# Small attention products on quarters of the TensorE array, with unpadded queries and probabilities, in a four-layer graph kernel

## The chip, the cores and the metric

The kernel runs on one core of a Trainium2 chip. The time is device microseconds of one execution; a comparison uses the median of several runs. The engines are TensorE (PE, with its weight loads as PEld), VectorE (DVE), ScalarE (ACT), GpSimd (POOL) and SyncE (SP, which issues all DMAs here). Each has its own instruction list and runs it in order; they meet at semaphores.

## What is computed

128 graphs of 64 nodes with 512 features go through four residual layers, each on `h = relu(layernorm(x))`. `adj` is one 64x64 matrix for all graphs. Layers 2 and 3 have 8 heads of 64 features:

```python
# layer 0: x = x + norm_adj @ (h @ W0) + b0
# layer 1: rel = adj.T * (q @ k.T); rel /= norm(rel, rows); x = x + rel @ v
# layer 2
attn = jnp.einsum('bhnd,bhmd->bhnm', q, k) * scale
attn = jnp.where(attn_mask[None, None] == 0, -jnp.inf, attn)
attn = jax.nn.softmax(attn, axis=-1)
o = jnp.einsum('bhnm,bhmd->bhnd', attn, v)...  @ w_proj + b_proj
return o + layernorm(o)                        # added to x
# layer 3: q, k, v with biases, the same masked softmax, out = weights @ v, added to x
```

## The kernel before

The 8192 rows are cut into 16 groups of 512 rows; a group is 4 tiles `t` of 128 rows, and a tile holds two graphs of 64 rows (`b` = 0, 1). All products run in float16 with each operand split into a high and a low half: `hi*hi + hi*lo + lo*hi`, so each product is three passes. ACT writes a high half out of PSUM, DVE then the low half.

**Order of work.** Each engine's list is written out by hand in its `body(gn, gb, ga, gp)`, run for i = -1 to 17. It handles four groups at once: `gn = i+1` (its first loads and norms), `gb = i` (layers 0 and 1), `ga = i-1` (layer 2 and the start of layer 3), `gp = i-2` (the end of layer 3). The order of calls in a body is the order on that engine; there is no scheduler.

**Attention.** `query`, `key` and `value` are 128x128 weights against 512 moving columns into the three banks `bank_p`. For `scores` the queries are kept padded: `q_hi`/`q_lo` hold, for each graph and pair of heads, a 128x128 block with two 64x64 queries on its diagonal and zeros elsewhere (`clear_blocks` on POOL writes the zeros once at the start), so one matmul with 128 contraction rows gives two heads of one graph. `attend` uses probabilities `prow`, padded in the same way, turned by a DMA transpose into `pt` (`turn_weights` on SP: one transpose of 128x1024 per tile in layer 2, two of 64x1024 in layer 3). Scores and attention outputs go to two banks `bank_z`, one per tile in turn; `z_bank` waits until DVE or ACT has read the tile two places earlier. `prow` and `pt` have two buffers, so tiles 2 and 3 wait for tiles 0 and 1.

**The softmax chain** of one tile: `scores` (PE), mask add and maximum (DVE, L1107 and L1112), subtraction (POOL L1451), `exp` (ACT L776), sum and inverse (DVE L1116, L1120, L1123), scaling (POOL L1458), `weights_hi` (ACT L786), `weights_lo` (DVE L1128), transpose (SP L259 or L264), `attend` (PE L537 in layer 2, L540 in layer 3). Behind `attend`, layer 2 has `attn2_hi` (ACT L791) and `attn2_lo` (DVE L1010), then `project2`; layer 3 has `result` (DVE L1161) and the store.

All L370 matmuls come from the helper `passes`; L520 is `scores`, L458 `relation1`, L417 `adj0`.

Of the kernel before, what the change touches and what calls it, by code (L numbers as in the profile page):

```python
# [30 lines left out]
P = 128  # L31
# [11 lines left out]
def gnn_kernel(nc, x, adj, w0, b0, wq1, wk1, wv1, wqkv2, wp2, bp2, gam2, bet2,  # L43
# [15 lines left out]
    with ExitStack() as ctx:  # L59
# [39 lines left out]
        prow = sb("prow", [P, 2, 2, NJ, 2 * B2, N], F16)  # L99
        pt = sb("pt", [P, 2, 2, 2, NJ, P], F16)  # L100
        pt_pairs = [pt[:, i, :, :, :, :].rearrange("p x y j c -> p (x y j c)")
                    .rearrange("p (s j b r q) -> p s j b r q", s=2, j=NJ, b=B2, r=2) for i in range(2)]
# [27 lines left out]
        bank_z = [bank(f"bank_z{i}") for i in range(2)]  # L130
# [5 lines left out]
        NB, NPJ, NZ = 22, 28, 16  # L136
# [10 lines left out]
        Z_S, Z_A = {2: 0, 3: 8}, {2: 4, 3: 12}  # L147
# [5 lines left out]
        def weights_in(L, g):  # L153
            return 16 * (3 * g + (1 if L == 2 else 3))
# [4 lines left out]
        def p_slot(g, j):  # L159
# [7 lines left out]
        adjt_done, blocks_zero = sem("adjt_done"), sem("blocks_zero")  # L167
# [37 lines left out]
                 ("P2", wp2, 1), ("Q3", wq3, 2), ("K3", wk3, 1), ("V3", wv3, 2)]  # L205
        slot_turn = {}
        for n, (name, _, slot) in enumerate(loads):
            slot_turn[name] = sum(1 for m in loads[:n + 1] if m[2] == slot)
# [11 lines left out]

        def weights_of(buf, t):
            return buf[:, t, :].rearrange("p (j b k) -> p j b k", j=NJ, b=B2)
# [9 lines left out]
        def _(sp):  # L232
# [8 lines left out]
            def store_rows(g, t):  # L241
                sp.wait_ge(z_read, NZ * g + Z_A[3] + t + 1)
                sp.dma_start(y_rows[bass.ds(g * ROWS + t * P, P), :], x_late[:, t, :]).then_inc(y_stored[t], 16)
# [6 lines left out]
            def turn_weights(L, g, t):  # L250
                sp.wait_ge(prow_lo, 8 * g + (4 if L == 3 else 0) + t + 1)
                if t >= 2:
                    sp.wait_ge(z_done, NZ * g + Z_A[L] + t - 1)
                elif L == 3:
                    sp.wait_ge(z_done, NZ * g + Z_A[2] + t + 3)
                elif g:
                    sp.wait_ge(z_done, NZ * (g - 1) + Z_A[3] + t + 3)
                if L == 2:
                    sp.dma_start_transpose(pt_pairs[t % 2].rearrange("p s j b r q -> p (s j b) (r q)"),  # L259
                                           prow[:, t % 2, :, :, :, :].rearrange("p s j b k -> p (s j b k)"))\  # L260
                      .then_inc(pt_in[t], 16)
                    return
                for r in range(2):
                    sp.dma_start_transpose(pt[:, t % 2, r, :, :, :].rearrange("p s j (b q) -> p (s j b) q", b=B2),  # L264
                                           prow[r * HD:(r + 1) * HD, t % 2, :, :, :, :]
                                           .rearrange("p s j b k -> p (s j b k)")).then_inc(pt_in[t], 16)

            def load_weights(n):
# [7 lines left out]
                sp.dma_start(stage[slot][:, :, :], src.rearrange("(c p) n -> p c n", p=P)).then_inc(stage_in[slot], 16)  # L276
# [4 lines left out]
            def load_biases():  # L281
                for dst, src1 in ((biasp, bp2), (gamma, gam2), (beta, bet2), (biasv, bv3)):
                    sp.dma_start(dst[:, :], src1.partition_broadcast(P)).then_inc(small_in, 16)
                for dst, src1 in ((bias_q, bq3), (bias_k, bk3)):
                    sp.dma_start(dst[:, :], src1.rearrange("(c p) -> p c", p=P),
                                 allow_slow_non_contiguous=True).then_inc(col_in, 16)

            def body(gn, gb, ga, gp):

                n, b, a, p = gn is not None, gb is not None, ga is not None, gp is not None  # L290
                if a:
                    turn_rows(2, ga, 1)
                    turn_rows(2, ga, 2)
                if b:
                    load_rows(gb, 3)
                if a:
                    turn_rows(2, ga, 3)
                if is_group(ga, 0):
                    load_weights(9)
                if is_group(gb, 0):  # L300
                    load_biases()
                if p:
                    turn_weights(3, gp, 0)
                if is_group(ga, 0):
                    load_weights(10)
                if p:
                    turn_weights(3, gp, 1)
                    turn_weights(3, gp, 2)
                    turn_weights(3, gp, 3)
                    store_rows(gp, 0)  # L310
                    store_rows(gp, 1)
                    store_rows(gp, 2)
                    store_rows(gp, 3)
                if is_group(gb, 0):
                    load_weights(1)
# [3 lines left out]
                if is_group(gb, 0):  # L319
                    load_bias0()  # L320
                    load_weights(2)
                    load_weights(3)
                if b:
                    turn_rows(1, gb, 0)
                    turn_rows(1, gb, 1)
                if a:
# [5 lines left out]
                if is_group(gb, 0):  # L332
                    load_weights(4)
                    load_weights(5)
                if a:
                    turn_rows(3, ga, 0)
                if is_group(gb, 0):
                    load_weights(6)
                if is_group(gn, 0):
                    load_weights(0)  # L340
                if is_group(gb, 0):
                    load_weights(7)
                if a:
                    turn_rows(3, ga, 1)
                    turn_rows(3, ga, 2)
                    turn_rows(3, ga, 3)
                if is_group(gb, 0):
                    load_weights(8)
                if n:
                    load_rows(gn, 0)  # L350
                if b:
                    turn_rows(2, gb, 0)
                if n:
                    load_rows(gn, 1)
                    load_rows(gn, 2)
# [8 lines left out]
        def _(pe):  # L364
# [118 lines left out]
            def z_bank(g, j):  # L483

                if counts(NZ * g + j - 1):
                    pe.wait_ge(z_read, NZ * g + j - 1)
                return bank_z[j % 2]
# [18 lines left out]
            def value(L, g, t):  # L506
                weights_here(f"V{L}", g, t)
                rows_product(p_bank(g, J_V[L] + t), f"V{L}", halves(g), t).then_inc(p_done, 1)

            def scores(L, g, t):  # L510

                bank_s = z_bank(g, Z_S[L] + t)
                if t == 0:
                    pe.wait_ge(p_lo, NPJ * g + J_K[L] + NC)
                for j in range(NJ):
                    for b in range(B2):
                        dst = bank_s[:, (j * B2 + b) * N:(j * B2 + b + 1) * N]
                        keys = slice(t * P + b * N, t * P + (b + 1) * N)
                        for n, (q, k) in enumerate(((q_hi, k_hi), (q_hi, k_lo), (q_lo, k_hi))):
                            mm = pe.matmul(dst, q[:, j, t * B2 + b, :], k[:, j, keys],  # L520
                                           start=(j == 0 and b == 0 and n == 0), stop=(n == 2), skip_group_check=True)
                mm.then_inc(z_done, 1)

            def attend(L, g, t):
                dst = z_bank(g, Z_A[L] + t)
                pe.wait_ge(pt_in[t], weights_in(L, g))
                pe.wait_ge(p_lo, NPJ * g + J_V[L] + t + 1)
                for h in range(H):
                    j, r = h // 2, h % 2
                    v = [v_nat[:, t, s, h * HD:(h + 1) * HD] for s in range(2)]  # L530
                    if L == 2:
                        p = [pt_pairs[t % 2][:, s, j, :, r, :] for s in range(2)]
                    else:
                        p = [pt[:, t % 2, r, s, j, :] for s in range(2)]
# [1090 lines left out]
```

## Time and profile before

| | |
|---|---|
| runs | 2136.64 us median of 3 (2135.67 to 2138.71) |
| profiled execution | 2138.55 us, span of its instructions 2136.8 us |
| PE busy | 2040.4 us, 95% of the span |
| DVE busy | 1550.1 us, 73% |
| POOL busy | 1146.0 us, 54% |
| ACT busy | 969.8 us, 45% |
| DMA queue, share of 16 engines | 40.3% |
| mean granted TensorE clock | 0.986 |

The span runs from the first to the last instruction; the 1.75 us between it and the execution's time lie around it. Matmul ends are modelled, so a PE that is "busy" need not run at its peak: the distance between starts says what a matmul costs.

### The profile page before, as it was taken

What the parts mean: (1) busy time and instruction counts of PE and PEld (TensorE: products, weight loads), DVE (VectorE), ACT (ScalarE), POOL (GpSimd) and SP (SyncE); (2) the same over time, 40 slices, a digit from 0 to 9 for tenths busy, and PEclk for the clock granted to TensorE, in tenths of its full rate; (3) what the DMA queues carried; (4) which work ended last, traced back from release to release, by engine and by line L of the source; (5) the groups of instructions that cost most, each with busy time, mean ns of one, the idle gap of its engine ahead of it and who ended that gap; (6) DMA issues with size and microseconds to landing.
All of it is one profiled execution on the core that took longest, in us unless ns stands there. A gap on an engine that the chain in (4) does not pass through costs nothing.

```text
span 2136.8 us, 39697 instructions
## 1 busy us (share of the span) xinstructions
PE 2040.4 (95%) x15473; PEld 1080.0 (51%) x15473; DVE 1550.1 (73%) x2699; ACT 969.8 (45%) x1521; POOL 1146.0 (54%) x1565
## 2 busy tenths in 40 slices
PE   6799999999999999999999999999999999999967
PEld 3445555555455545545554555545545554554434
DVE  5686777877677786776877677787767778676665
ACT  3545444454434535444453444535443453544422
POOL 5364655646455564645656455564645656464452
PEclk9899999999999999999999999999999999999988
DMA  5533444344245433434444234533424453243333
GB/s 158 163 60 58 75 78 84 70 75 89 55 75 84 86 70 62 87 75 75 75 81 83 55 73 78 88 70 73 92 55 75 80 90 70 60 86 59 70 65 60
DMA packets 497403, 166.48 MB, mean 78 GB/s; under 512 B 474560, under 2 KB 474560, under 8 KB 497216
## 3 DMA queue, kind: packets, MB, share of 16 engines
q1 hardware_dynamic: 497216, 163.94, 40.3%
q8 instruction: 123, 2.02, 0.4%
q14 instruction: 64, 0.52, 0.1%
HBM read 29.66 MB, written 16.78 MB: 22 GB/s over the span
## 4 chain that ended last, share of the span: by engine, by line
PE 91%; DVE 4%; issue 1%; DMA 1%; POOL 1%; ACT 1%; SPq 0%; POOLq 0%; DVEq 0%; ACTq 0%
PE bank_p L370 53%; PE bank_b L370 25%; PE bank_z L520 4%; PE bank_b L417 3%; PE bank_z L540 2%; PE bank_b L458 2%; PE bank_z L537 1%; DMA pt<-prow 1%; PE bank_b L467 1%; DVE bn L992 1%; DMA ht<-h 1%; DVE work L1140 0%; DVE ht L1010 0%; DVE adj_sc L946 0%; PE bank_z L391 0%
## 5 line engine op out<-in xcount | busy, mean ns | idle before, releaser
L1433 POOL TENSOR_SCALAR var_eps<-mean_var 128x1 f32<-128x1 f32 x320 | 97.9, 306 | 427.4 <-DVE mean_var L997 416.5
L370 PE MATMUL bank_p<-ht,Q_hi 128*128 128x512 f16 x1024 | 307.3, 382 | 17.2 <-DMA ht<-h 17.2
L370 PE MATMUL bank_p<-V_hi,ht 128*128 128x512 f16 x1024 | 317.8, 379 | 0.0
L370 PE MATMUL bank_p<-ht,K_hi 128*128 128x512 f16 x1024 | 304.6, 379 | 0.0
L1436 POOL TENSOR_TENSOR rstd<-var_eps,neg_half 128x1 f32<-128x1 f32 x320 | 192.8, 603 | 26.7
L370 PE MATMUL bank_p<-ht,Q_lo 128*128 128x512 f16 x512 | 195.3, 381 | 0.0
L370 PE MATMUL bank_p<-ht,K_lo 128*128 128x512 f16 x512 | 194.0, 379 | 0.0
L370 PE MATMUL bank_p<-V_lo,ht 128*128 128x512 f16 x512 | 194.0, 379 | 0.0
L1451 POOL TENSOR_TENSOR work<-work,row_max 128x512 f32<-128x512 f32 x128 | 132.4, 1044 | 100.2 <-DVE row_max L1112 100.2
L776 ACT ACTIVATE work<-work 128x512 f32<-128x512 f32 x128 | 80.3, 627 | 222.4 <-POOL work L1451 222.4
L1458 POOL TENSOR_TENSOR work<-work,row_inv 128x512 f32<-128x512 f32 x128 | 133.9, 1046 | 74.5 <-DVE row_inv L1123 73.9
L370 PE MATMUL bank_p<-P_hi,ht 128*128 128x512 f16 x512 | 159.7, 384 | 4.2 <-DVE ht L1010 4.2
L370 PE MATMUL bank_b<-W_hi,ht 128*128 128x512 f16 x512 | 162.4, 379 | 1.0 <-DVE ht L1008 1.0
L370 PEld LDWEIGHTS bank_p<-ht,Q_hi 128*128 128x128 f16 x1024 | 97.5, 98 | 125.7 <-issue 20.6
L370 PE MATMUL bank_b<-V_hi,ht 128*128 128x512 f16 x512 | 160.0, 379 | 0.0
L370 PEld LDWEIGHTS bank_p<-V_hi,ht 128*128 128x128 f16 x1024 | 100.2, 98 | 115.4 <-DVE v_nat L1008 0.4
L370 PEld LDWEIGHTS bank_p<-ht,K_hi 128*128 128x128 f16 x1024 | 99.2, 98 | 117.3
L370 PE MATMUL bank_b<-ht,M_hi 128*128 128x512 f16 x512 | 152.2, 379 | 0.5 <-DMA ht<-h 0.5
L1128 DVE TENSOR_TENSOR prow<-work,prow 128x512 f16<-128x512 f32 x128 | 119.2, 932 | 26.2 <-ACT prow L786 25.8
L1445 POOL TENSOR_TENSOR x_late<-x_mid,beta 128x512 f32<-128x512 f32 x64 | 80.5, 1268 | 106.1 <-DMA out_dram<-x_late 90.4
L1078 DVE SCALAR_TENSOR_TENSOR q_lo<-bank_p,bias_q,q_hi 64x512 f16<-64x512 f32 x128 | 95.8, 748 | 55.8 <-ACT q_hi L755 53.9
L1081 DVE TENSOR_TENSOR q_lo<-bank_p,q_hi 64x512 f16<-64x512 f32 x128 | 88.1, 689 | 52.5 <-ACT q_hi L757 51.0
(148 smaller groups left out, 4875.6 us busy)
## 6 DMA issues: line engine op xcount, KB each, us to landing
x_in<-in_x_dram SPq DMA_DIRECT2D x64, 256.0 KB, 2.8
out_dram<-x_late SPq DMA_DIRECT2D x64, 256.0 KB, 2.3
ht<-h SPq DMA_TRANSPOSE x192, 3.2
pt<-prow SPq DMA_TRANSPOSE x192, 4.5
x_mid<-in_L_gnn_weight_dram SPq DMA_DIRECT2D x1, 1024.0 KB, 5.8
x_late<-in_L_gnn_Wq_dram SPq DMA_DIRECT2D x1, 1024.0 KB, 10.9
work<-in_L_gnn_Wk_dram SPq DMA_DIRECT2D x1, 1024.0 KB, 10.2
x_mid<-in_L_gnn_Wv_dram SPq DMA_DIRECT2D x1, 1024.0 KB, 5.3
```

The lines of the kernel that those rows point to most:

```text
L370: mm = pe.matmul(dst, lhs[a], rhs[b], start=(n == 0), stop=(n == 3 * len(pairs) - 1))
L417: mm = pe.matmul(dst[:, c * P:(c + 1) * P], h_b[:, t % 2, c * P:(c + 1) * P], adj_norm_t[:, :], start=(c == 0), stop=(c == NC - 1), skip_g ...
L520: mm = pe.matmul(dst, q[:, j, t * B2 + b, :], k[:, j, keys], start=(j == 0 and b == 0 and n == 0), stop=(n == 2), skip_group_check=True)
L776: act.activation(work[:, t, :], work[:, t, :], ACT.Exp, scale=SCALE / (WS * WS)).then_inc(exp_ready[L], 1)
L1078: sub = dve.scalar_tensor_tensor(out=q_lo[blocks], in0=src, scalar=bias_q[f, c:c + 1], in1=q_hi[blocks], op0=ALU.add, op1=ALU.subtract)
L1081: sub = dve.tensor_tensor(q_lo[blocks], src, q_hi[blocks], ALU.subtract)
L1128: dve.tensor_tensor(prow[:, t % 2, 1, :, 0:4:3, :], weights_of(work, t), prow[:, t % 2, 0, :, 0:4:3, :], ALU.subtract).then_inc(prow_lo, 1)
L1433: pool.tensor_scalar(var_eps[:, L, t:t + 1], mean_var[:, L, t, 1:2], LN_EPS, None, ALU.add)\
L1436: pool.tensor_tensor(rstd[:, L, t:t + 1], var_eps[:, L, t:t + 1], neg_half[:, :], ALU.pow)\
L1445: pool.tensor_tensor(dst, a, b, ALU.add).then_inc(sem_, 1)
L1451: pool.tensor_tensor(heads, heads, row_max[:, t, :].unsqueeze(2).broadcast_to((P, H, N)), ALU.subtract).then_inc(sub_ready[L], 1)
L1458: pool.tensor_tensor(heads, heads, row_inv[:, t, :].unsqueeze(2).broadcast_to((P, H, N)), ALU.mult).then_inc(prob_ready, 1)
```

## The change

Queries and probabilities lose their padding, and the small products run on quarters of the array.

- `q_hi`/`q_lo` have the shape of the keys: one ACT and one DVE instruction of 128x512 per chunk in place of two of 64x512. The weight columns of Q and K are reordered at load time so that heads 0 to 3 lie in partitions 0 to 63 and heads 4 to 7 in 64 to 127 (`r` = 0, 1). `clear_blocks` is gone.
- `scores` and `attend` become 48 matmuls of 64x64 weights and 64 moving columns per tile, in place of 24. The row half is `r`, the column half is the graph `b` (in layer 2's `attend` half of the heads). The two row halves write different banks of the pair `z_pair`, so two tiles share the pair and one signal `z_done` covers both.
- `value` becomes 48 matmuls of 128x64 weights and 256 moving columns per tile, in place of 12 of 128x128 and 512, so that its result lies by halves of the heads.
- `turn_weights` is one transpose of 128x512 per tile in both layers; `prow` and `pt` have four buffers.
- `attn2_hi`/`attn2_lo` take two tiles at once (128x1024).
- The bodies of all engines are written in a new order; layer 3's first two `scores` move to the end of the body before.

```diff
-        q_hi, q_lo = (sb(f"q_{s}", [P, NJ, NT * B2, P], F16) for s in ("hi", "lo"))
+        q_hi, q_lo = (sb(f"q_{s}", [P, NC, ROWS], F16) for s in ("hi", "lo"))
-        prow = sb("prow", [P, 2, 2, NJ, 2 * B2, N], F16)
-        pt = sb("pt", [P, 2, 2, 2, NJ, P], F16)
+        prow = sb("prow", [P, NT, 2, NJ, 2, N], F16)
+        pt = sb("pt", [P, NT, 2, NJ, P], F16)
...
+        z_pair = ctx.enter_context(nc.psum_tensor("bank_z", [P, 2 * D], F32))
+        bank_z = [z_pair[:, i * D:(i + 1) * D] for i in range(2)]
...
             def turn_weights(L, g, t):
                 sp.wait_ge(prow_lo, 8 * g + (4 if L == 3 else 0) + t + 1)
...
+                sp.dma_start_transpose(pt[:, t, :, :, :].rearrange("p s j c -> p (s j) c"),
+                                       prow[:, t, :, :, :, :].rearrange("p s j r k -> p (s j r k)"))\
+                  .then_inc(pt_in[t], 16)
...
             def value(L, g, t):
+                        for b in range(B2):
+                            rows = slice(t * P + b * N, t * P + (b + 1) * N)
+                            for r in range(2):
+                                heads = slice(r * NJ * HD, (r + 1) * NJ * HD)
+                                mm = pe.matmul(dst[r * HD:(r + 1) * HD, b * NJ * HD:(b + 1) * NJ * HD],
+                                               a[:, c, rows], w[f"V{L}"][:, c, heads],
...
             def scores(L, g, t):
-                bank_s = z_bank(g, Z_S[L] + t)
+                if t % 2 == 0:
+                    z_free(g, Z_S[L] + t // 2)
...
+                    for n, (q, k) in enumerate(((q_hi, k_hi), (q_hi, k_lo), (q_lo, k_hi))):
+                        for r in range(2):
+                            for b in range(B2):
+                                rows = slice(t * P + b * N, t * P + (b + 1) * N)
+                                mm = pe.matmul(bank_z[r][half(b), (2 * j + t % 2) * N:(2 * j + t % 2 + 1) * N],
+                                               q[half(r), j, rows], k[half(r), j, rows],
...
+                if t % 2:
+                    mm.then_inc(z_done, 1)
...
             def attend(L, g, t):
+                        for n, (sv, sp_) in enumerate(((0, 0), (0, 1), (1, 0))):
+                            for r in range(2):
+                                for b in range(B2):
+                                    mm = pe.matmul(bank_z[r][half(b), (2 * j + t % 2) * HD:(2 * j + t % 2 + 1) * HD],
+                                                   pt[half(r), t, sp_, j, half(b)],
+                                                   v_nat[half(r), t, sv, (b * NJ + j) * HD:(b * NJ + j + 1) * HD],
...
-            def clear_blocks():
-                for blocks in (q_hi, q_lo):
-                    pool.memset(blocks[:, :, :, :], 0.0)
-                zero = pool.memset(prow[:, :, :, :, :, :], 0.0)
```

**PE, layer 2, the attention outputs of tiles 2 and 3** (L537 is `attend` before and L588 after; the `P_hi` rows are `project2`, the sizes are the output's). Before:

```order
L370 MATMUL bank_p<-P_hi,ht 128x512
L537 MATMUL bank_z<-pt,v_nat 64x128 [waits p_lo,pt_in2,z_read]
L537 MATMUL bank_z<-pt,v_nat 64x128 x23
L537 MATMUL bank_z<-pt,v_nat 64x128 [waits p_lo,pt_in3,z_read]
L537 MATMUL bank_z<-pt,v_nat 64x128 x23
L370 MATMUL bank_p<-P_hi,ht 128x512 [waits z_read,p_lo]
```

Now:

```order
L400 MATMUL bank_p<-P_hi,ht 128x512
L588 MATMUL bank_z<-pt,v_nat 64x64 [waits p_lo,pt_in2,z_read]
L588 MATMUL bank_z<-pt,v_nat 64x64 x47
L588 MATMUL bank_z<-pt,v_nat 64x64 [waits p_lo,pt_in3]
L588 MATMUL bank_z<-pt,v_nat 64x64 x47
L400 MATMUL bank_p<-P_hi,ht 128x512 [waits z_read,p_lo]
```

Each tile has twice as many matmuls with half the outputs, and only the first tile of a pair waits for the banks (`z_read`).

**DVE, the same place in the program** (`prow` rows are `weights_lo`, `ht<-bank_z` is `attn2_lo`, `v_nat` is `value_lo`). Before:

```order
L1008 TENSOR_TENSOR v_nat<-bank_p,v_nat 128x512
L1010 SCALAR_TENSOR_TENSOR ht<-bank_z,ht 128x4x128
L1128 TENSOR_TENSOR prow<-work,prow 128x4x2x64
L1008 TENSOR_TENSOR v_nat<-bank_p,v_nat 128x512
L1021 SCALAR_TENSOR_TENSOR x_in<-bank_b,x_in 128x512
L1010 SCALAR_TENSOR_TENSOR ht<-bank_z,ht 128x4x128
L1128 TENSOR_TENSOR prow<-work,prow 128x4x2x64
```

Now:

```order
L1194 TENSOR_TENSOR prow<-work,prow 128x2x4x64
L1066 BN_STATS bn<-x_in 128x6
L1084 SCALAR_TENSOR_TENSOR ht<-bank_z,ht 128x4x256
L1194 TENSOR_TENSOR prow<-work,prow 128x2x4x64
L1082 TENSOR_TENSOR v_nat<-bank_p,v_nat 128x512
L1071 BN_AGGR mean_var<-bn 128x2
```

The low half of tile 2's probabilities now stands ahead of the reading of the first pair's outputs; that of tile 3 stands behind it, and the reading is one instruction for two tiles.

## Rows read from the trace of the kernel before

**Rows 1.** The page: the chain that ended last, by engine.

```profile
PE 91%; DVE 4%; issue 1%; DMA 1%; POOL 1%; ACT 1%; SPq 0%; POOLq 0%; DVEq 0%; ACTq 0%
```

**Rows 2.** Middle 14 groups: us; busy of PE, PEld, DVE, ACT, POOL; clock; DMA.

```profile
177.10:1959.50 1782.40, 1759.28 (x13498) 931.51 (x13497) 1326.22 (x2338) 829.63 (x1316) 988.91 (x1358) 1.00 0.41 75
```

**Rows 3.** PE's waits in the middle 14 groups: total us, times, longest.

```profile
PE bank_z L537 <- DVE ht L1010: 7.7, 4, 2.0
PE bank_z L537 <- issue: 3.6, 10, 0.7
```

**Rows 4.** Timeline of PE (start us, length us): two tiles' `scores`, first and next operation.

```profile
1011.69 0.19 PE L520 MATMUL bank_z<-k_hi,q_hi 128*128 128x64 f16 x1
...
1013.09 0.38 PE L370 MATMUL bank_b<-W_hi,ht 128*128 128x512 f16 x1
```

**Rows 5.** Timeline of PE, one tile's `value`, first matmul and the next operation.

```profile
1018.97 0.38 PE L370 MATMUL bank_p<-V_hi,ht 128*128 128x512 f16 x1
...
1021.56 0.19 PE L520 MATMUL bank_z<-k_hi,q_hi 128*128 128x64 f16 x1
```

**Rows 6.** Timeline of PE around one layer-2 `attend` without a wait.

```profile
1033.31 0.38 PE L370 MATMUL bank_b<-W_hi,ht 128*128 128x512 f16 x1
1033.62 0.87 PE L537 MATMUL bank_z<-pt,v_nat 128*64 128x128 f16 x24
1034.42 0.39 PE L370 MATMUL bank_p<-P_hi,ht 128*128 128x512 f16 x1
```

**Rows 7.** Timeline of that `attend`'s first 0.07 us.

```profile
1033.62 0.25 PE L537 MATMUL bank_z<-pt,v_nat 128*64 128x128 f16 x2
```

**Rows 8.** The same two by lines: busy us, mean ns of one.

```profile
L537 PE MATMUL bank_z<-pt,v_nat 128*64 128x128 f16 x2 | 0.3, 243 | 0.0
```

**Rows 9.** Timeline of PE, `relation1` (48 matmuls), first and the next operation.

```profile
1060.21 0.22 PE L458 MATMUL bank_b<-k_hi,ht 128*128 128x128 f16 x1
...
1062.89 0.38 PE L370 MATMUL bank_b<-V_hi,ht 128*128 128x512 f16 x1
```

**Rows 10.** Timeline of PE, one layer-3 `attend`.

```profile
990.15 0.86 PE L540 MATMUL bank_z<-v_nat,pt 128*128 128x64 f16 x24
```

**Rows 11.** DVE by line, whole span: busy us, mean ns | idle before.

```profile
L1128 DVE TENSOR_TENSOR prow<-work,prow 128x512 f16<-128x512 f32 x128 | 119.2, 932 | 26.2 <-ACT prow L786 25.8
...
L1010 DVE SCALAR_TENSOR_TENSOR ht<-bank_z,ht 128x512 f16<-128x512 f32 x64 | 44.1, 689 | 16.9 <-ACT ht L791 16.3
```

**Rows 12.** ACT by line, whole span, columns as above.

```profile
L786 ACT ACTIVATE prow<-work 128x512 f16<-128x512 f32 x128 | 78.5, 625 | 73.5 <-DMA pt<-prow 59.2 <-POOL work L1458 14.4
...
L791 ACT ACTIVATE ht<-bank_z 128x512 f16<-128x512 f32 x64 | 38.2, 597 | 84.1 <-PE bank_z L537 82.9
```

**Rows 13.** DMA issues of the page: count, median us from issue to landing.

```profile
ht<-h SPq DMA_TRANSPOSE x192, 3.2
pt<-prow SPq DMA_TRANSPOSE x192, 4.5
```

**Rows 14.** Timeline of the start.

```profile
2.62 2.34 SPq L239 DMA_DIRECT2D x_in<-in_x_dram  x4
...
4.64 3.51 POOL L1425 MEMSET q_hi<- 128x4096 f16 x1
4.81 6.88 DVE L946 TENSOR_SCALAR adj_sc<-adj_bd,deg 128x128 f32<-128x128 f32 x1 [0.69 <-POOL deg L1421]
...
11.55 3.58 POOL L1426 MEMSET prow<- 128x4096 f16 x1
...
12.85 2.37 DVE L992 BATCH_NORM_STATS2 bn<-x_in 128x6 f32<-128x512 f32 x1
```

**Rows 15.** The loads of `x_in` in the first 20 us, issue to landing.

```profile
DMA to landing us min/median/max: 5.9/6.1/6.2
```

**Rows 16.** The chain that ended last, in the last 25 us.

```profile
2115.87 4.47 DMA pt<-prow
...
2120.35 0.02 ACTq L781
```

More of the change, by code:

```diff
@@ L507, in value, with half @@
                 weights_here(f"V{L}", g, t)
-                rows_product(p_bank(g, J_V[L] + t), f"V{L}", halves(g), t).then_inc(p_done, 1)
+                dst = p_bank(g, J_V[L] + t)
+                n = 0
+                for c in range(NC):
+                    for a, w in ((ht_hi(g), w_hi), (ht_hi(g), w_lo), (ht_lo(g), w_hi)):
+                        for b in range(B2):
[4 more added lines that the diff above has]
+                                               a[:, c, rows], w[f"V{L}"][:, c, heads],
+                                               start=(n == 0 and b == 0), stop=(n == 3 * NC - 1), skip_group_check=True)
+                        n += 1
+                mm.then_inc(p_done, 1)
+            def half(i):
+                return slice(i * HD, (i + 1) * HD)
             def scores(L, g, t):
-                bank_s = z_bank(g, Z_S[L] + t)
+                if t % 2 == 0:
+                    z_free(g, Z_S[L] + t // 2)
                 if t == 0:
@@ L515, in scores @@
                 for j in range(NJ):
[L516 to L521, printed above, removed]
@@ L553, in body @@
                 if p:
-                    scores(3, gp, 0)
-                    scores(3, gp, 1)
-                    value(3, gp, 1)
                     scores(3, gp, 2)
@@ L649, in body @@
                     value(3, ga, 0)
+                    scores(3, ga, 0)
+                    scores(3, ga, 1)
+                    value(3, ga, 1)
             for i in range(-1, GROUPS + 2):
@@ L659, in conv_flat @@
                 act.wait_ge(stage_in[slot], 16 * slot_turn[name])
-                act.activation(w_hi[name][:, :, :], stage[slot][:, :, :], ACT.Copy, scale=WS).then_inc(conv_hi, 1)
+                if parts(name) == 1:
+                    act.activation(w_hi[name][:, :, :], stage[slot][:, :, :], ACT.Copy, scale=WS).then_inc(conv_hi, 1)
+                    return
+                for r in range(2):
+                    cp = act.activation(head_cols(w_hi[name], r), head_stage(slot, r), ACT.Copy, scale=WS)
+                cp.then_inc(conv_hi, 1)
             def conv_m1(c):
@@ L964, in conv_flat @@
             def conv_flat(name):
[L965 removed]
+                if parts(name) == 1:
+                    lo_weights(conv_count[name], w_lo[name][:, :, :], stage[slots[name]][:, :, :], w_hi[name][:, :, :])
+                    return
+                dve.wait_ge(conv_hi, conv_count[name])
+                for r in range(2):
+                    sub = dve.scalar_tensor_tensor(out=head_cols(w_lo[name], r), in0=head_stage(slots[name], r), scalar=WS,
+                                                   in1=head_cols(w_hi[name], r), op0=ALU.mult, op1=ALU.subtract)
+                sub.then_inc(conv_lo, 1)
             def conv_m1(c):
```

697 lines of the change are left out of this document (342 added, 355 removed).

## The prediction

> **What bounds the kernel now.** The chain that ended last comes first: PE holds 91% of the span, no other engine more than 4% [rows 1]. The busy times by stretch come second: in the middle 14 groups PE is busy 1759.28 of 1782.40 us at full clock, and DVE, the next, 1326.22 [rows 2]. So in the steady part a microsecond of PE work removed is a microsecond gained, as long as nothing else comes to be waited for; PE's idle time there is 23.1 us, 1.65 us per group. The table of waits says where part of it lies: ahead of layer 2's `attend`, 7.7 + 3.6 us, 0.8 us per group [rows 3]. Third, the timeline of PE: because matmul lengths are modelled, I read distances between starts.
>
> **What a small product costs now.** Two tiles of `scores` are 48 matmuls from 1011.69 to 1013.09: 29.2 ns each, 0.70 us a tile [rows 4]. A tile of `value` is 12 matmuls from 1018.97 to 1021.56: 2.59 us, 216 ns for 512 columns [rows 5]. `relation1`, full weights and 128 columns, takes 2.68 us for 48: 56 ns [rows 9]. Layer 3's `attend`: the last of 24 starts 0.86 - 0.19 = 0.67 us after the first, 29 ns each, 0.70 us a tile [rows 10].
>
> Layer 2's `attend` is the one place where the kernel already works on a part of the array: 64 weight columns, outputs for the upper or lower 64 partitions. After the 512-column matmul at 1033.31 something could start at 1033.53; the next full matmul starts at 1034.42 [rows 6]. These 0.89 us hold 24 matmuls of 128 columns. One after the other at 56 ns they would need 1.34 us, so the two column halves run side by side; the first two together last 0.25 us where one lasts 243 ns, so they start some 0.01 us apart [rows 7, 8]. Side by side throughout, 12 x 56 ns = 0.67 us, which leaves 0.22 us for going into the divided array and out again: 0.11 us per switch.
>
> **The change, per group.**
>
> *Quarters.* `scores` and `attend` are 48 matmuls per tile, 12 on each quarter. No row shows row halves at work. Lower bound: all four quarters side by side at the 29 ns of a 64-column matmul, 12 x 29 = 0.35 us. A looser bound from the start distance: if each of four starts takes the 0.01 us seen between two [rows 7, 8], a round takes 40 ns and a tile 0.48 us. Upper bounds are rivals below. The nearest row is the column-half block, where nothing beyond the switch was lost, so I stay near the lower end: 32 ns per round, 0.38 us a tile. Eight tiles of `scores` save 8 x (0.70 - 0.38) = 2.56 us, layer 3's `attend` 4 x 0.32 = 1.28, layer 2's 4 x (0.67 - 0.38) = 1.16. Sum 5.00 us.
>
> *Values.* Two column halves of 24 matmuls with 256 columns. Between 56 ns for 128 columns and 216 for 512 a straight line gives 109 ns for 256, so 2.62 us against 2.59: 8 x 0.03 = 0.24 us lost. The halves' side-by-side running is what rows 6 show.
>
> *Switches.* Before, three stretches per group use the divided array (tiles 0, 1, and 2 with 3 of layer 2's `attend`): 6 switches. Now I count along PE's list: layer 3's first `value`, `scores`, `value`, `scores`, `value` and back, 6; its four `attend` between full products, 8; two pairs of layer-2 `scores`, 4; `value`, `attend`, `value`, `project2`, 4; the second pair of `attend`, 2. That is 24 if a change between 128x64 and 64x64 parts counts like one from the full array. 18 more at 0.11 us: 1.98 us lost. Bounds: 14 if changes between the two divided forms are free (0.4 us better), and no row shows one dearer.
>
> Net 5.00 - 0.24 - 1.98 = 2.78 us per group.
>
> *Waits.* Two tiles now share a signal, and DVE's list puts the low half of tile 3's probabilities in layer 2 behind the reading of the first pair's outputs. From the end of tile 1's `attend` (time 0): ACT reads 128x1024, at most 2 x 0.597 us, I take 1.1; DVE likewise at most 2 x 0.689, I take 1.3 [rows 11, 12]. So the reading ends at 2.4. ACT's high half of tile 3 is ready at 1.1 + 0.6 + 0.63 = 2.3, and DVE's low half takes 0.93, to 3.3. The transpose moves half of what the `ht` transposes move: between 1.6 us (half of their 3.2) and the 4.5 of the old `pt` transposes [rows 13]; I take 3.0, so tile 3 lands at 6.3 (4.9 to 7.8). PE meanwhile does `value` 2.62, `project2` 2.59 and tile 2, 0.38, with three switches: it arrives at 5.9. Wait 0.4, between 0 and 1.9. `project2` itself arrives at 2.8 and finds its operand at 2.4. That replaces the 0.8 us waited at the same place now; with some 0.4 for the second pair's reading I book no change, from 1.65 better (all idle time gone) to 1.9 worse. Queued behind DVE's waiting read are that low half and the values' low halves, so SP's transpose and PE's tile 3 wait for it too.
>
> *Other engines.* The queries' instructions on ACT and DVE halve, and the weights' transposes halve in size. None of these stands on the path while PE is 98.7% busy, so they count nothing; DVE with 74% of the stretch has 456 us of cover there.
>
> *Start.* DVE's scaling of a 128x128 tile takes 6.88 us and its first statistics 2.37 while POOL clears `q_hi`, `q_lo` and `prow`, from 4.64 to 15.13 [rows 14]. The clearing is gone. The first rows of x, issued at 2.62, land 6.1 us later, at 8.7 [rows 15]; a statistics instruction then ends near 9.4 rather than at 15.2. Gain 5.8 us; at least 0 if a load takes its place.
>
> *End.* Tile 2's high half waits at ACT until tile 0's transpose, 4.47 us under way, has landed at 2120.35 [rows 16]. Four buffers remove that wait. Gain 4.5, between 0 and 10.
>
> **Sum.** I count 15 groups, since the first and last lie partly in the start and end: 15 x 2.78 = 41.7, with 5.8 and 4.5 makes 52.0 us. From the profiled execution's 2138.55 us that is 2086.5; its time stands 1.9 us above the median of the runs, so the runs may be that much lower. I predict **2086 us**. Own range of this case: rounds of 29 ns give 9 us, no idle time at all 25; rounds of 40 ns cost 23, waits at their bound 28. So 2052 to 2137, and to 2048 with the end at its best.
>
> **Rivals.**
>
> *The row halves take turns.* Rows 6 show column halves only. Then a tile needs 24 x 29 = 0.70 us: nothing is gained in `scores` or layer 3, 0.12 us is lost in layer 2, and switches and values stay: 2.34 us lost per group, 35 us, less 10 for start and end: **2163 us**. For it: no row shows rows divided. Against it: the two row halves read other partitions and write other banks.
>
> *Starts stay 29 ns apart whatever the quarter.* No long stretch here starts matmuls faster than that on average. Then a tile takes 48 x 29 = 1.39 us, 0.69 or 0.72 more; with values and switches 13.4 us per group: **2329 us**. Against it: the two starts 0.01 us apart [rows 7, 8]. The Trainium skill, TensorE: Matmul & The Clock Gate, section "Wait — 56ns, not 53.3ns?", states that start-to-start never drops below about 25 ns however few columns there are; held across quarters that would be an estimated 1.2 us a tile and some 2283 us. The trace contradicts it for matmuls on different column halves, and agrees for one array.
>
> *The pair wait grows* (the other side by one mechanism). Place: layer 2's tile 3, as above. The booked gain is 52 / 15 = 3.5 us per group, so it decides when the transpose lands 3.5 us after PE arrives beyond the booked 0.4, at 9.8, that is 6.5 us after its issue. With 7.5 us it gives 15 us more than now: **2154 us**. For it: three engines now stand in a row between the two pairs. Against it: the landing median of 4.5 for larger ones.
>
> **How the numbers follow.** Forecast 0.74; row halves in turn 0.08; fixed start distance 0.05; pair wait 0.08 (0.05 of it slower, the rest level); faster than its range 0.03; rounds between 40 and 58 ns, still slightly faster, 0.02. Range 2048 to 2140: outside lie 0.13 of the first two rivals, 0.04 of the pair wait and 0.03 below. A measurement of this kernel tells about 0.2% from no change. Faster 0.74 + 0.03 + 0.02 = 0.79, same 0.03, slower 0.18.
>
> **What would show it.** In the timeline after: a `scores` pair lasting 0.7 to 1.0 us for 96 matmuls at full clock; `value` still 2.6 us; gaps near 0.1 us at each switch; PE's idle time per group near 1.6 us; first statistics of x before 10 us. Wrong would be a `scores` pair of 1.4 us or more, a `value` of 5 us, or a wait of several us at the second pair of layer 2's `attend`.

## The result, and the profile after

| | before | after |
|---|---|---|
| median of runs | 2136.15 us of 4 (2134.62 to 2138.71) | 2079.23 us of 4 (2077.07 to 2080.04) |
| profiled execution, span | 2138.55, 2136.8 us | 2078.81, 2077.0 us |

The ratio is 0.9731, with a 95% interval from 0.9714 to 0.9748. The page of the kernel after: busy time and share of PE, and the chain that ended last by engine (answers to [rows 1]).

```profile
PE 1997.0 (96%) x26225; PEld 1186.4 (57%) x26225; DVE 1455.8 (70%) x2543; ACT 886.7 (43%) x1365; POOL 1144.4 (55%) x1562
...
PE 85%; DVE 6%; DMA 5%; ACT 1%; issue 1%; POOL 1%; SPq 0%; DVEq 0%; POOLq 0%; ACTq 0%
```

Then the middle 14 groups after, with the columns of [rows 2]; and PE's waits there, total, times, longest, which answer to [rows 3].

```profile
171.30:1907.30 1736.00, 1724.15 (x22906) 1025.09 (x22905) 1253.74 (x2198) 756.18 (x1177) 998.20 (x1358) 1.00 0.32 61
```

```profile
PE bank_z L588 <- DMA pt<-prow: 9.0, 21, 1.3
PE bank_z L568 <- issue: 0.8, 1, 0.8
PE bank_z L598 <- DMA pt<-prow: 0.7, 1, 0.7
```

PE is still the bound. A group takes 124.0 us instead of 127.3, and PE's modelled idle time in these 14 groups fell from 23.1 to 11.9 us. The waits for DVE ahead of layer 2's `attend` are gone; waits for turned probabilities stand there now, so that PE's waiting at that place fell only from 11.3 us to 9.0. More went elsewhere. Waits of full products for DVE (3.0 us) are gone. Ahead of layer 3's `attend` stood the largest entry before, for which the profile names no releaser; 1.4 us are left there. The entry before:

```profile
PE bank_z L540 <- issue: 8.4, 11, 1.3
```

The first and last start of `square_sum1`, eight short matmuls in every group, cut the span into three parts. Before, then after:

```profile
L467 PE MATMUL bank_b<-ones,h_b x128: 167/250/250, 69.5 to 1960.2; 128*128 128x1 f32 x128
```

```profile
L497 PE MATMUL bank_b<-ones,h_b x128: 167/250/250, 62.5 to 1908.0; 128*128 128x1 f32 x128
```

The start became 7.0 us shorter, the 15 intervals 45.2 (1890.7 to 1845.5), the end 7.6 (176.6 to 169.0): 59.8 us of span.

**The small products after,** on PE's timeline (start, length): one layer-3 `attend` and the next operation (answers to [rows 10]), a pair of `scores` between its neighbours ([rows 4]), one tile of `value` ([rows 5]; its last row is the next operation).

```profile
971.92 0.58 PE L598 MATMUL bank_z<-v_nat,pt 64*64 64x64 f16 x48
972.43 0.39 PE L400 MATMUL bank_p<-ht,Q_hi 128*128 128x512 f16 x1
...
988.37 0.38 PE L400 MATMUL bank_b<-W_hi,ht 128*128 128x512 f16 x1
988.68 0.22 PE L568 MATMUL bank_z<-k_hi,q_hi 64*64 64x64 f16 x4
...
989.59 0.39 PE L400 MATMUL bank_b<-W_hi,ht 128*128 128x512 f16 x1
...
1008.81 0.41 PE L546 MATMUL bank_p<-V_hi,ht 128*64 128x256 f16 x4
1011.56 0.39 PE L400 MATMUL bank_p<-P_hi,ht 128*128 128x512 f16 x1
```

The pair of `scores` starts 0.91 us ahead of the next product. Its 96 starts are 8.3 ns apart (0.79 us); the last 0.12 us are the way back to the full array. A full product's last matmul stands 0.31 us ahead of the pair where full ones follow each other at 0.216, so the way in costs 0.09. `attend` takes 0.51 us, 0.39 and the same exit. `value` takes 2.75, 2.62 and an exit of 0.13.

**A wait that varies.** Layer 2's first pair of `attend` in the group at 1006 us, tile 3 of the same group, and the first pair in the group at 1256:

```profile
1006.46 0.58 PE L588 MATMUL bank_z<-pt,v_nat 64*64 64x64 f16 x48
1008.31 0.58 PE L588 MATMUL bank_z<-pt,v_nat 64*64 64x64 f16 x48 [1.27 <-DMA pt<-prow]
...
1015.13 0.57 PE L588 MATMUL bank_z<-pt,v_nat 64*64 64x64 f16 x48 [0.30 <-DMA pt<-prow]
...
1256.09 1.16 PE L588 MATMUL bank_z<-pt,v_nat 64*64 64x64 f16 x96
```

At tile 1 PE waited 1.27 us in one group and next to nothing in the other. The DMA queues tell them apart: in each case the first 2.6 us behind the issue of tile 1's transpose (1003.7 to 1006.4 us, and 1253.4 to 1256.0), with transfers of instructions where there were any, and the time from issue to landing.

```profile
q8 instruction: 1, 0.02, 2.2%
...
pt<-prow SPq DMA_TRANSPOSE x1, 4.5
```

```profile
pt<-prow SPq DMA_TRANSPOSE x1, 3.2
```

In the first, a 16 KB transfer of instructions ran beside the transpose, which landed after 4.5 us; in the second there was none, and it took 3.2. Over the 16 groups: in five a transfer of 16 KB starts 0.6 to 2.6 us behind the issue of tile 1's transpose, and there `attend` of tile 1 starts 4.26 to 4.51 us behind the issue; in the other eleven 3.24 to 3.36. These transfers grew with the instructions (before, then after; count and MB):

```profile
q8 instruction: 123, 2.02, 0.4%
```

```profile
q8 instruction: 207, 3.39, 0.7%
```

The trace after has some 53,000 instructions of PE, weight loads and waits included: 256 for each of the 207.

### The profile page after: what moved, and what is told of

It is laid out like the page before. It is cut to its first block, busy times and chain, and to the rows that moved or that the text cites. A ratio compares the mean times of both kernels' runs of the same rounds, so it can differ in the third digit from the quotient of the medians.

```text
span 2077.0 us, 60822 instructions
## 1 busy us (share of the span) xinstructions
PE 1997.0 (96%) x26225; PEld 1186.4 (57%) x26225; DVE 1455.8 (70%) x2543; ACT 886.7 (43%) x1365; POOL 1144.4 (55%) x1562
## 4 chain that ended last, share of the span: by engine, by line
PE 85%; DVE 6%; DMA 5%; ACT 1%; issue 1%; POOL 1%; SPq 0%; DVEq 0%; POOLq 0%; ACTq 0%
PE bank_p L400 38%; PE bank_b L400 25%; PE bank_p L546 11%; DMA pt<-prow 5%; PE bank_b L447 3%; PE bank_z L568 2%; PE bank_b L488 2%; PE bank_z L598 1%; DVE prow L1194 1%; PE bank_z L588 1%; DVE ht L1084 1%; ACT ht L850 1%; DVE row_sum L1182 1%; DVE work L1173 1%; PE bank_b L497 1%
## 5 line engine op out<-in xcount | busy, mean ns | idle before, releaser
L546 PE MATMUL bank_p<-V_hi,ht 128*64 128x256 f16 x4096 | 326.5, 274 | 0.0
L1479 POOL TENSOR_SCALAR var_eps<-mean_var 128x1 f32<-128x1 f32 x320 | 80.7, 252 | 276.2 <-DVE mean_var L1071 263.8
L546 PEld LDWEIGHTS bank_p<-V_hi,ht 128*64 128x64 f16 x4096 | 221.5, 110 | 16.0 <-issue 9.4
L1482 POOL TENSOR_TENSOR rstd<-var_eps,neg_half 128x1 f32<-128x1 f32 x320 | 204.8, 640 | 26.7
L1497 POOL TENSOR_TENSOR work<-work,row_max 128x512 f32<-128x512 f32 x128 | 139.0, 1091 | 132.6 <-DVE row_max L1178 132.6
L546 PE MATMUL bank_p<-V_lo,ht 128*64 128x256 f16 x2048 | 199.5, 273 | 0.4 <-issue 0.3
L1504 POOL TENSOR_TENSOR work<-work,row_inv 128x512 f32<-128x512 f32 x128 | 145.4, 1136 | 87.9 <-DVE row_inv L1189 87.9
L833 ACT ACTIVATE v_nat<-bank_p 128x512 f16<-128x512 f32 x128 | 75.5, 590 | 117.6 <-PE bank_p L546 117.6
L546 PEld LDWEIGHTS bank_p<-V_lo,ht 128*64 128x64 f16 x2048 | 115.4, 110 | 0.8 <-issue 0.5
```

Source lines behind the costliest of these rows:

```text
L546: mm = pe.matmul(dst[r * HD:(r + 1) * HD, b * NJ * HD:(b + 1) * NJ * HD], a[:, c, rows], w[f"V{L}"][:, c, heads], start=(n == 0 and b == 0 ...
L833: act.activation(v_nat[:, t, 0, :], p_slot(g, j)[:, :], ACT.Copy).then_inc(p_hi, 1)
L1479: pool.tensor_scalar(var_eps[:, L, t:t + 1], mean_var[:, L, t, 1:2], LN_EPS, None, ALU.add)\
L1482: pool.tensor_tensor(rstd[:, L, t:t + 1], var_eps[:, L, t:t + 1], neg_half[:, :], ALU.pow)\
L1497: pool.tensor_tensor(heads, heads, row_max[:, t, :].unsqueeze(2).broadcast_to((P, H, N)), ALU.subtract).then_inc(sub_ready[L], 1)
L1504: pool.tensor_tensor(heads, heads, row_inv[:, t, :].unsqueeze(2).broadcast_to((P, H, N)), ALU.mult).then_inc(prob_ready, 1)
```

## The experiments

Each one changes the kernel after; a time is a median, its ratio is to the kernel before in the same series of runs.

**1. The clearing put back.**

```diff
+            for blocks in (q_hi, q_lo, k_hi, k_lo):
+                pool.memset(blocks[:, :, :], 0.0).then_inc(blocks_zero, 1)
+            pool.memset(prow[:, :, :, :, :, :], 0.0).then_inc(blocks_zero, 1)
```

> The changed kernel, but POOL again clears as many bytes at the start as before (q_hi, q_lo, k_hi, k_lo and prow, five instructions, of the size of the three of before). My theory: the start became 7.1 us shorter because this clearing is gone, which had slowed DVE's first instructions (the scaling of a 128x128 tile took 6.88 us beside it). Then DVE's scaling takes several us again, the first square-sum matmul of the first group moves from 62.5 us back to near 69, and the run is 5 to 8 us longer than the changed kernel (about 2086 against 2079, ratio to before near 0.976). Rival: the start became shorter because of the new order of the loads and bodies; then the first square-sum stays near 62.5 and the time within 2 us of the changed kernel's. From the first group's end on nothing differs by either theory.

Measured: 2086.92 us (2084.48 to 2088.24), ratio 0.9766 (0.9749 to 0.9783), 7.7 us more than the change alone. DVE's scaling, the last clearing and DVE's first statistics in this run, then the two of DVE in the kernel after (answers to [rows 14]):

```profile
4.88 10.41 DVE L1016 TENSOR_SCALAR adj_sc<-adj_bd,deg 128x128 f32<-128x128 f32 x1 [0.70 <-POOL deg L1478]
...
11.71 3.51 POOL L1482 MEMSET prow<- 128x4096 f16 x1
...
16.45 0.69 DVE L1069 BATCH_NORM_STATS2 bn<-x_in 128x6 f32<-128x512 f32 x1
```

```profile
4.80 0.35 DVE L1013 TENSOR_SCALAR adj_sc<-adj_bd,deg 128x128 f32<-128x128 f32 x1 [0.70 <-POOL deg L1473]
...
8.56 0.69 DVE L1066 BATCH_NORM_STATS2 bn<-x_in 128x6 f32<-128x512 f32 x1 [2.17 <-DMA x_in<-in_x_dram]
```

One DVE instruction of 0.35 us was held for 10.41 us, until the last of five clearings on POOL had ended. The rival is out. The first `square_sum1` moved from 62.5 to 71.4 us, the 15 intervals stayed (1845.2 us). It came 1.9 us later than the 69.5 of the kernel before, as the first statistics start at 16.45 us here and at 12.85 there.

**2. Values on the full array** (left out: the layout by halves of the heads, so `attend` gets values in another order).

```diff
-                        for b in range(B2):
-                            for r in range(2):
-                                mm = pe.matmul(dst[r * HD:(r + 1) * HD, ...], a[:, c, rows], w[f"V{L}"][:, c, heads], ...)
+                        mm = pe.matmul(dst[:, :], a[:, c, rows], w[f"V{L}"][:, c, :], ...)
```

> The changed kernel, but the values are made by 12 matmuls of 128x128 weights and 512 columns per tile again, without division of the array; the values then lie otherwise than attend takes them, so the output is not the reference's. My theory: a switch into, out of or between divided forms costs 0.09 to 0.15 us wherever PE does not wait anyway. Layer 3 then has 4 switches in place of 6 around scores and values (0.35 us less), layer 2 has 2 in place of 4 around values and attend (0.29 us less), 8 tiles of values are 0.03 us shorter each (0.24), and adj0 behind a full product loses its extra 0.10: 0.9 to 1.0 us per group, 14 to 16 us over 16 groups, about 2064 us. Rival: the time is taken back at the waits for turned probabilities in layer 2 (PE comes earlier to tiles 1 and 3); then those waits grow by up to 0.4 us per group and 8 us or less is left, about 2071 or more.

Measured: 2076.41 us, but from 2068.56 to 2078.62; ratio 0.9722 (0.9701 to 0.9743), not to be told from the change alone. Its profile is of the fastest run. There the layer-2 waits for turned probabilities grew from 9.0 to this (total, times, longest):

```profile
PE bank_z L584 <- DMA pt<-prow: 13.2, 25, 2.1
```

The median lies where the rival put it, that one profile nearer to the theory. The spread between runs is not explained; this kernel has other numbers of instructions, hence other places for their transfers.

**3. Layer 3's `attend` in pairs**, four switches fewer.

```diff
                     query(2, ga, 0)
+                    query(2, ga, 1)
                     attend(3, gp, 0)
-                    query(2, ga, 1)
                     attend(3, gp, 1)
...
+                    query(2, ga, 3)
                     attend(3, gp, 2)
-                    query(2, ga, 3)
                     attend(3, gp, 3)
```

> The changed kernel, but on PE the four attends of layer 3 stand in two pairs, attend 0 and 1 behind query 1 and attend 2 and 3 behind query 3 of layer 2, in place of one between every two full products. Four switches per group go, two full to quarters (0.093) and two back (0.118): 0.42 us per group, 6.7 us over 16 groups, about 2072.5 us. Nothing is signalled later, as only the second tile of a pair signals. Rival: the switch is paid inside stretches that waits of DVE or of the transposes cover anyway, or a query taken earlier waits for its bank; then less than 2 us is gained.

Measured: 2072.28 us (2071.37 to 2073.57), ratio 0.9700 (0.9684 to 0.9716): 7.0 us less, 0.43 us per group, 0.11 per switch.

**4. The same matmuls in another order over the quarters.** Only the loops over `r`, `b` and `i` are moved outward.

```diff
 scores:   -  for j: for n: for r: for b       + for r: for j: for n: for b
 attend 3: -  for j: for n: for r: for b       + for b: for j: for n: for r
 attend 2: -  for jj: for b: for n: for r: for i   + for r: for i: for jj: for b: for n
```

> The changed kernel with the same small matmuls in another order: scores does all of one row half before the other (alternating between the two column halves), layer 3's attend all of one graph's column half before the other (alternating between the two row halves), layer 2's attend all 12 of a quarter before the next quarter. Theory A: a quarter takes a new matmul only every 29 to 33 ns, and starts come in the list's order; then only two, two and one quarters are at work at a time: a pair of scores takes 1.4 to 1.6 us in place of 0.79, an attend of layer 3 0.70 to 0.79 in place of 0.39, an attend of layer 2 1.4 to 1.6 in place of 0.39, and the whole is some 12 us per group, 150 to 200 us, longer. Theory B: what limits is the distance of 8.3 ns between any two starts; then all three stay as they are and the time is within 5 us of the changed kernel. Theory C: the row halves share something; then layer 3's attend, which alternates between row halves only, is much slower than scores per matmul.

Measured: 2157.63 us, one run, 78 us more. On PE's timeline, first matmul and next operation: a layer-3 `attend` (two row halves in turn), a pair of `scores` (two column halves in turn), a pair of layer-2 `attend` (one quarter at a time).

```profile
1002.59 0.85 PE L598 MATMUL bank_z<-v_nat,pt 64*64 64x64 f16 x48
1003.37 0.39 PE L400 MATMUL bank_p<-ht,Q_hi 128*128 128x512 f16 x1
...
1019.90 0.22 PE L568 MATMUL bank_z<-k_hi,q_hi 64*64 64x64 f16 x2
...
1021.25 0.39 PE L400 MATMUL bank_b<-W_hi,ht 128*128 128x512 f16 x1
...
1047.42 2.52 PE L588 MATMUL bank_z<-pt,v_nat 64*64 64x64 f16 x96
1049.87 0.39 PE L400 MATMUL bank_p<-P_hi,ht 128*128 128x512 f16 x1
```

Less the exit of 0.12, a matmul takes (2.45 - 0.12) / 96 = 24.3 ns on one quarter, 12.8 on two column halves, 13.8 on two row halves, against 8.3 on four. So order matters (theory B falls), but a quarter is free again after 24 ns, not 29 to 33, so theory A's 12 us per group were more than twice the 78 / 16 = 4.9 measured. Row halves work side by side nearly as column halves do, which theory C denied. Four quarters cost 33 ns per round where one costs 24: they are not wholly independent. The Trainium skill, TensorE: Matmul & The Clock Gate, section "Wait — 56ns, not 53.3ns?", gives some 25 ns as the least distance between starts: the rows agree for one quarter and contradict it across quarters.

**5. Tile 1's low half earlier on DVE** (on top of 3).

```diff
                     weights_lo(2, ga, 0)
+                    weights_lo(2, ga, 1)
                     scores(2, ga, 3)
                     softmax_sum(2, ga, 2)
                     softmax_inv(2, ga, 2)
-                    weights_lo(2, ga, 1)
```

> The kernel with layer 3's attends in pairs (2072.3 us), and on DVE the low half of layer 2's probabilities of tile 1 stands right behind that of tile 0, ahead of the mask add of tile 3 and the sum of tile 2. My theory of the wait that the prediction missed, at the second tile of layer 2's first pair: the transpose of tile 1 leaves late because its low half stood 1.4 us behind its high half in DVE's list. Then the transpose is issued about 0.95 us earlier, the wait at tile 1 falls from 1.3 to about 0.4 us, and as nothing else is late the kernel gains 0.7 to 0.9 us per group, 10 to 14 us: 2058 to 2062. Rival 1: the delay is the landing itself (the transposes of the rows for layer 1 are issued right behind), so the wait stays and the time is 2071 to 2073. Rival 2: tiles 2 and 3, whose sums and low halves now come 0.6 us later, take the time back at the second pair; then the wait at tile 3 grows from 0.45 to over 1 us, and 2066 or more is seen.

Measured: 2080.11 us (2075.69 to 2082.68), ratio 0.9731 (0.9716 to 0.9745): 8 us worse than 3. The gain that the theory of a late issue promised did not come. PE's waits in 171 to 1905 us of its fastest run:

```profile
PE bank_z L588 <- DMA pt<-prow: 9.7, 20, 2.0
PE bank_p L400 <- DVE ht L1081: 1.3, 6, 0.3
```

In nine groups tile 1 does not wait at all (five in run 3), and its waits over the 16 groups fell from 5.4 to 2.8 us; but single groups still wait up to 1.0 us there, and tile 3 waits longer in 13 of the 16, mostly by 0.1 us, in one by 1.7. That is rival 2's direction; how the other four runs lose 1 to 7 us more was not profiled and stays open.

**6. The query ahead of `adj0`** (on top of 3).

```diff
+                    query(2, ga, 2)
                     adj0(gb, 2)
-                    query(2, ga, 2)
                     adj0(gb, 3)
```

> The kernel with layer 3's attends in pairs (2072.3 us), and on PE the query of chunk 2 stands ahead of adj0 of tile 2, so that this float32 product no longer follows a stretch on quarters. My theory: the first float32 matmuls behind a divided stretch lose 0.10 us beyond the switch; then adj0 of tiles 2 and 3 together take 1.78 to 1.80 us (now 0.995 and 0.89, 1.885), and the time falls by 0.1 us per group, 1.6 us, to about 2070.7, at the edge of what can be told. Rival: the 0.10 us belongs to every product that follows, or to the four fp32 weights of a tile; then query takes 0.10 us longer in its place and the time stays at 2072.

Measured: 2071.70 us (2069.76 to 2072.71), ratio 0.9691 (0.9678 to 0.9704); against 3 no difference that can be told. The timeline tells: behind a divided stretch (run 3), then behind a query (run 6), `adj0` and the next operation.

```profile
963.62 1.16 PE L447 MATMUL bank_b<-adj_norm_t,h_b 128*128 128x128 f32 x8
964.61 0.59 PE L400 MATMUL bank_p<-ht,Q_hi 128*128 128x512 f16 x2
```

```profile
965.68 1.95 PE L447 MATMUL bank_b<-adj_norm_t,h_b 128*128 128x128 f32 x16
967.47 0.38 PE L400 MATMUL bank_p<-ht,Q_hi 128*128 128x512 f16 x1
```

One tile takes 0.99 us behind the divided stretch, two take 1.79 behind a query: the float32 product loses 0.10 us there, and the query in its place loses only 0.01.

**7. Runs 5 and 6 together.**

> All three changes of order together on the changed kernel: layer 3's attends in pairs, the low half of tile 1 first on DVE, the query ahead of adj0. If each holds by itself: 7 + 12 + 1.6 us below the changed kernel's 2079, about 2058. If the waits take back what the order on DVE gives: 2070.

Measured: 2076.37 us (2074.27 to 2080.19), ratio 0.9716 (0.9701 to 0.9731), above both times expected and 4.7 us more than run 6: again the order on DVE costs more than it gives.

**8 and 9. Moving the transfers of instructions** (on top of 6). Run 8 puts 22 semaphore increments per group, which nobody waits for, between matmuls of full products on PE; run 9 has 105 more at the start.

```diff
 passes(...):
+                        if pad and n == 6:
+                            pe.sem_inc(padded, 1)
 run 9 alone, ahead of everything on PE:
+            for _ in range(105):
+                pe.sem_inc(padded, 1)
```

> The kernel with layer 3's attends in pairs and the query ahead of adj0 (2071.7 us), plus 22 semaphore increments per group in PE's list, in the middle of full products, that nobody waits for. PE's list has 3306 instructions per group and the profile shows 16 KB transfers of instructions, one per 256 of PE's instructions; with 22 more it is 3328 = 13 x 256 per group, so that these transfers fall at the same place in every group. In the profiles so far five to six of the 16 groups have such a transfer between 0 and 2.6 us behind the issue of tile 1's transpose in layer 2, and exactly there the tile's attend starts 4.1 to 4.8 us behind the issue, elsewhere 3.2 to 3.5. Theory: the transfer of instructions delays the transpose. Here the transfers lie at about 4 us behind the issue in all groups, so no group has the long landing and the waits at tile 1 shrink from 9 to about 3 us in all: 2064 to 2068. Rival 1: the long landings belong to the groups 5 to 9 for another reason (loads of x, stores); they stay there and the time is 2071 to 2073. Rival 2: the increments cost PE about as much as they save; then the waits shrink but the time stays.

> As the kernel with 22 increments per group, with 105 more increments once at the start, which moves the transfers of instructions by 105 PE instructions, onto tile 1's transpose in layer 2. Theory: now every group, or nearly every one, has a transfer 0 to 2.6 us behind the issue of that transpose and a start of attend 4.1 to 4.8 us behind it; tile 1's wait is about 1.2 us in all groups, 15 us more than with the transfers aside: 2079 to 2083. Rival 1 (landings belong to the groups): the same time as the kernel with 22 increments. Rival 2 (cost of the increments): 105 more at the start cost at most 2 us.

Measured: run 8 **2063.05 us** (2061.20 to 2064.24), ratio 0.9648 (0.9634 to 0.9661), the fastest of all and 8.7 us less than run 6, a little below the range expected; run 9 2092.67 us (2085.54 to 2094.24), ratio 0.9777 (0.9761 to 0.9794), some 10 us above its range. First and last `square_sum1` and the waits for turned probabilities in layer 2, 171 to 1905 us, of run 8 and of run 9:

```profile
L501 PE MATMUL bank_b<-ones,h_b x128: 167/250/250, 62.1 to 1894.3; 128*128 128x1 f32 x128
```

```profile
PE bank_z L592 <- DMA pt<-prow: 6.1, 14, 1.9
```

```profile
L503 PE MATMUL bank_b<-ones,h_b x128: 167/250/250, 73.0 to 1923.8; 128*128 128x1 f32 x128
```

```profile
PE bank_z L594 <- DMA pt<-prow: 15.4, 24, 1.9
```

Run 8's intervals take 1832.2 us, 6.5 less than run 6's (62.3 to 1901.0). In 13 of its 16 groups no 16 KB transfer meets the transpose and tile 1 starts 3.2 to 3.5 us behind the issue. In one of the others a 16 KB transfer does (4.5 us), in one a smaller one of 8 KB (4.1), and in one PE itself came late. In run 9 a transfer starts 0.4 to 3.1 us behind the issue in all 16, and tile 1 starts after 3.6 to 5.1 us; its intervals take 1850.8 us, 18.6 more than run 8's. The same transpose in run 9 and in run 8, in the group near 1250 us:

```profile
q8 instruction: 1, 0.02, 3.0%
...
pt<-prow SPq DMA_TRANSPOSE x1, 4.3
```

```profile
pt<-prow SPq DMA_TRANSPOSE x1, 3.2
```

Rival 1 falls: the long landings follow the transfers, not the groups. But the wait for the transpose is only a part of what the transfers cost. Over the middle 14 groups run 9 takes 16.1 us more than run 8: 9 of them ahead of layer 2's `attend`, 7 inside `value`, where PE waits for nothing that the profile shows. Eleven times it pauses there in the middle of a tile, 3.8 us in all, each time 2.2 to 2.9 us behind the start of a 16 KB transfer of instructions. In one such pause the last of six matmuls starts at 721.39 us and the next at 721.86, where 0.11 us is usual:

```profile
721.16 0.49 PE L552 MATMUL bank_p<-V_hi,ht 128*64 128x256 f16 x6
721.86 0.30 PE L552 MATMUL bank_p<-V_hi,ht 128*64 128x256 f16 x2 [0.20 <-issue]
```

The kernel after has four such pauses in `value`, 1.0 us, and one of 0.8 us in `scores`; run 8 has none in its 15 intervals. That PE had run out of instructions there is likely, but not shown, as the profile names no releaser. The other 3.1 us of `value` are two stretches of 3.4 us in which the granted clock stood at its lower level, 1.2 GHz. Both come behind waits at tile 1, of 1.89 and 1.82 us; a wait of 1.9 us at tile 3 in run 8 was followed by no such fall. The first of the two stretches, with the columns of [rows 2]:

```profile
400.80:404.20 3.40, 3.40 (x36) 2.62 (x30) 2.51 (x4) 1.26 (x3) 0.39 (x3) 0.50 1.05 77
```

Between run 6 and run 8 it is alike: of the 5.8 us that the middle 14 groups gained, 2.8 lie ahead of layer 2's `attend`, and most of the rest are pauses inside `value` and `scores`. The largest other part of run 9's loss is at the start: 105 increments in a row put the first matmul off from 5.5 to 17.0 us and the first `square_sum1` by 10.9, far above the 2 us allowed. Between matmuls of 512 columns run 8's cost nothing that shows.

## Why the prediction was right, and where it was not

**The time.** 2086 was predicted; 2079.23 came, inside the range. The sum ran from the profiled execution: 52.0 us forecast there, 59.7 measured (2138.55 to 2078.81).

**Quarters.** 0.38 us a tile was predicted, 0.39 to 0.40 measured, since a round takes 33 ns and not 32. Run 4 shows why the rivals fell: row halves run side by side, and starts on different quarters need not stand 24 ns apart.

**Values.** 2.62 us predicted, 2.62 measured.

**Switches.** 0.11 each predicted; 0.09 in, 0.12 to 0.13 out, and 0.11 on average in run 3. They are paid: four fewer gave 7 us. What the count missed is `adj0`, which stands behind a divided stretch twice per group, behind `value` and behind layer 3's second `attend`, and loses 0.10 each time, 0.2 us per group (run 6 for the second). The bound of 14 was miscounted: six of the 24 switches, not four, lie between the two divided forms, which would leave 12. None of the six was free: from `scores` or `attend` to `value` 124 ns lie between starts that otherwise are 8.3 ns apart.

**Waits.** This step failed. It booked no change, with 0.4 us at layer 2's tile 3; PE's idle time fell by 0.8 us per group. Tile 3 came close (0.30 us in the row above). But the step had no wait at tile 1, where 5.5 of the 9.0 us lie, 4.6 of them in five groups, and it weighed only the order on ACT, DVE and SP. What it left out are the transfers of instructions: the change made PE's list some 70% longer, the transfers that bring it went from 123 to 207, and where one meets the transpose, the transpose lands about 1 us later (runs 8 and 9). The Trainium skill, Runtime: NRT & Kernel Launch, section "Instruction fetch mechanics", states that instructions come in blocks of 16 KiB, 256 of them, and that crossing a block's end is mostly hidden. The count agrees; the cost is not hidden here, neither from the DMA beside the transfer nor, as the pauses of run 9 suggest, from PE. The change still came out ahead in waits, and not where the step looked: of the 0.8 us per group, 0.5 went ahead of layer 3's `attend`, 0.2 at full products and less than 0.2 ahead of layer 2's `attend`. Which part of the change removed the first of these was not tested.

**Per group** the forecast was 2.78 us. The middle 14 groups gained 3.3 each: 0.8 of idle time, where nothing was booked, and 2.5 of PE's busy time (1759.28 to 1724.15 us), a little less than the forecast. `adj0` accounts for 0.2 of what is missing and the rounds of 33 ns for about as much; that this is somewhat more than is missing lies within the rounding of the switches. The interval ahead of these groups became 1.2 us longer (108.8 in place of 107.6), which brings 15 intervals to 45.2 / 15 = 3.0. That the forecast's 41.7 stands so near to 45.2 is in part luck: the middle groups gave 7.4 us more than booked, the interval ahead of them 4.0 less.

**Start.** 5.8 predicted, 7.0 in the trace, 7.7 in run 1: the cause was right, the size too small. The first statistics ended at 9.25 us, 6.0 earlier than before; where the other 1.0 of the 7.0 us comes from was not tested.

**End.** 4.5 predicted. The 7.6 us from the last `square_sum1` hold about one group's gain of 3.0 too, which leaves 4.6. No run took the four buffers alone, so this was not tested.

**The pair wait** did not grow at tile 3; its rival is out.

## What to carry to other kernels

Dividing the array pays for small products when consecutive matmuls go to different quarters; count every entry and exit at about 0.1 us, and put divided stretches together. Splitting matmuls lengthens the instruction list, and the transfers that bring it share the DMA engines with short transfers that a bound engine waits for; pauses of the bound engine behind such a transfer, for which the profile names no wait, are a second cost to look for. Where a wait comes in some groups and not in others, compare the DMA queues of the two before reordering any engine.

## What was not expected of the hardware

- Starts on four quarters stand 8.3 ns apart, a quarter by itself takes a matmul of 64 columns every 24.3 ns.
- A 16 KB transfer of instructions made a transpose land after 4.3 to 4.5 us in place of 3.2. 22 idle instructions per group, which moved these transfers, gained 8.7 us, 2.8 of them at this wait.
- In run 9 PE paused eleven times in the middle of `value`, up to 0.5 us at a time and with no wait in the profile, 2.2 to 2.9 us behind the start of such a transfer.
- 105 semaphore increments in a row on PE took some 11 us at the start.
- A float32 product loses 0.10 us behind a divided stretch, a float16 one 0.01.
- One DVE instruction of 0.35 us was held for 10.41 us, through five clearings on POOL.
